# One DMA for all row groups of an unscaled weight, and the gate lookups written at the head of each chunk, in a fused two-layer transformer kernel

## The chip, the cores and the metric

The kernel runs on all 8 cores of one Trainium2 chip. Each core works on two of the 16 sequences (4,096 tokens) with its own copy of the weights, and no core talks to another. The metric is the device time in microseconds of the slowest core for one execution of the whole program.

## What is computed

Two layers on an input of 16 x 2048 x 1024. Each adds an attention-like part and a feed-forward part to the normalised input's residual:

```python
xn = _layernorm(x)
x = x + _L0_attn_ref(xn, ...) + _L0_ffn_ref(xn, ...)     # layer 0
xn = _layernorm(x)
x = x + _L1_attn_ref(xn, ...) + _L1_ffn_ref(xn, ...)     # layer 1
```

The part on which this change bears most is layer 0's feed-forward, a mixture of 16 experts of which the two best count per token, and two shared experts:

```python
s = softmax(einsum('bsd,ed->bse', u, centroids) + expert_biases)
topk_vals, topk_idx = top_k(s, 2)
g_topk = sum(one_hot(topk_idx, 16) * topk_vals[..., None], axis=-2)
xe = einsum('bsd,eod->bseo', u, Wr) + br              # Wr: 16 x 1024 x 1024
routed = einsum('bse,bseo->bso', g_topk, xe)
shared = (einsum('bsd,eod->bso', u, Ws) + sum(bs, axis=0)) / 2
return u + routed + shared
```

## The kernel before

All activations of a core stay in SBUF: `xs` (the residual) and `xn` (the normalised input), each 128 partitions x 8 groups `kg` x 4,096 tokens in bf16. Tokens are worked off in 8 chunks of 512. The program runs in four stages with a fence between them: layer norm and layer 0's attention part (to about 836 us), the experts (gates from 836 to 972, the 16 routed experts to about 3626, the shared ones to about 3966), layer norm with layer 1's feed-forward, and layer 1's attention from about 4453 us on.

A small planner (`Prog.add`) keeps one list of instructions per engine, in the order in which they are added. An instruction waits for the last writer of what it reads, and for the last writer and all readers of what it writes. Two DMAs that write the same resource therefore follow each other: the second is issued only when the first has landed. Each engine runs its own list in order and does not wait for the other engines' lists but through these dependencies. On each queue at most 6 DMAs are in flight (`NLANES`).

`load_w` (line 282) fetches a weight of `kgs` x 128 rows and `M` columns. Without a scale it issues on GpSimd's queue one DMA per group of 128 rows (line 287). They read float32 and write bf16, and all of them write the one resource `dest_res`. With a scale (the shared experts) it loads through a staging buffer and GpSimd multiplies (line 304). It is called for `wq_b`, `w0_b`, `w2_b` and `w1_b` of layer 0's attention (40 DMAs), for `wr_b` of the routed experts (8 for each of 16 experts), and for `wo_b` of layer 1's attention (2 in each of 8 head groups).

The experts' loop (`phase_moe`) takes the routed experts in 8 pairs `p`. `wr_b` has two slots, one for each expert of a pair, each with a resource of its own. For a pair and a chunk:

- the gate rows of both experts are looked up from `gT` into `grow` by two small DMAs on ScalarE's queue (line 687 for chunk 0, line 720 for the next chunk; the latter are written after the matmuls of the expert),
- each gate row is spread over 128 partitions by a matmul of TensorE (line 691) into PSUM and cast to `gbs` by VectorE (line 695),
- VectorE multiplies `xn` with `gbs` to `su`, 8 products for each expert (line 701),
- TensorE does 64 matmuls for expert slot 0 and then 64 for slot 1, 8 output blocks of 8 (line 713), both into the same 8 PSUM banks,
- VectorE adds each bank to `xs` (line 731).

So the 64 matmuls of slot 0 in chunk 7 of a pair are the last readers of slot 0's weights, and the loads of the next pair's slot 0 can start when they have ended; the same holds for slot 1, 64 matmuls later.

Of the kernel before, what the change touches and what calls it, by code (L numbers as in the profile page):

```python
# [15 lines left out]
TC = 512  # L16
NCH = T // TC
# [163 lines left out]
class KB:  # L181
# [100 lines left out]
    def load_w(self, dram2d, dest, dest_res, kgs, M, dest_kg0=0, scale=None, tag=""):  # L282
        P = self.P
        if scale is None:
            for kg in range(kgs):
                src = dram2d[kg * 128:(kg + 1) * 128, :]
                P.add("gpsimd", lambda e, src=src, kg=kg: e.dma_start(  # L287
                    out=dest[:, dest_kg0 + kg, 0:M], in_=src),
                    writes=(dest_res,), dma=True)
            return  # L290
        nchunk = (M + 255) // 256
        si = 0
        for kg in range(kgs):
            for cc in range(nchunk):
                c0 = cc * 256
                c1 = min(M, c0 + 256)
                slot = si % 2
                si += 1
                src = dram2d[kg * 128:(kg + 1) * 128, c0:c1]
                P.add("sync", lambda e, src=src, slot=slot, w=c1 - c0:  # L300
                      e.dma_start(out=self.stg[:, slot, 0:w], in_=src),
                      writes=(self.stg_r[slot],), dma=True)
                P.add("gpsimd", lambda e, kg=kg, c0=c0, c1=c1, slot=slot:
                      e.tensor_scalar(out=dest[:, dest_kg0 + kg, c0:c1],  # L304
                                      in0=self.stg[:, slot, 0:c1 - c0],
                                      scalar1=scale, scalar2=None, op0=ALU.mult),
                      reads=(self.stg_r[slot],), writes=(dest_res,))
# [297 lines left out]
    def phase_moe(self):  # L605
        nc, P = self.nc, self.P
# [4 lines left out]
        gT, gT_r = self.tile("gT", [16, T], BF16, NCH)  # L611
# [3 lines left out]
        grow, grow_r = self.tile("grow", [1, 2, 512], BF16, 2)  # L615
        for ch in range(NCH):
            for tt in range(TC // 128):
# [9 lines left out]
                    reads=(self.cent_r[0],) + tuple(self.xn_r[kg][ch] for kg in range(G)), writes=(self.pb_r[bS],))  # L627
                def gate_math(e, bS=bS, s_i=s_i):
# [6 lines left out]
                      writes=(self.sq16_r[s_i], self.col1_r[2 * s_i], self.col1_r[2 * s_i + 1]))  # L635
                P.add("scalar", lambda e, s_i=s_i: e.activation(
                    out=self.sq16[:, s_i, :], in_=self.sq16[:, s_i, :], func=AF.Exp,
                    bias=self.col1[:, 2 * s_i:2 * s_i + 1], scale=1.0),
                    reads=(self.sq16_r[s_i], self.col1_r[2 * s_i]), writes=(self.sq16_r[s_i],))
                def gate_math2(e, s_i=s_i):  # L640
# [24 lines left out]
                      writes=(self.sq16_r[s_i], self.col1_r[2 * s_i], self.col1_r[2 * s_i + 1],  # L665
                              self.fstg_r[0]))
                P.add("tensor", lambda e, s_i=s_i, bT=bT: e.matmul(
                    out=self.pb[bT][0:16, 0:128], lhsT=self.sq16[:, s_i, :], rhs=self.ident[:],
                    start=True, stop=True, is_transpose=True),
                    reads=(self.sq16_r[s_i], self.ident_r[0]), writes=(self.pb_r[bT],))  # L670
                P.add("scalar", lambda e, bT=bT, tsl=tsl: e.copy(
                    out=gT[:, tsl], in_=self.pb[bT][0:16, 0:128]),
                    reads=(self.pb_r[bT],), writes=(gT_r[ch],))
        for p in range(9):
            shared = (p == 8)
            for i, eidx in enumerate((2 * p, 2 * p + 1) if not shared else (0, 1)):
                src = wrap[eidx] if not shared else wsap[eidx]
                self.load_w(src, wr_b[:, i, :, :], wr_rs[i], G, 1024,
                            scale=None if not shared else 0.5)
            for ch in range(NCH):  # L680
                c0 = ch * TC
                cs = slice(c0, c0 + TC)
                if not shared:
                    if ch == 0:
                        for i in range(2):
                            eidx = 2 * p + i
                            P.add("scalar", lambda e, eidx=eidx, cs=cs, i=i: e.dma_start(
                                out=grow[:, i, :], in_=gT[eidx:eidx + 1, cs]),
                                reads=(gT_r[ch],), writes=(grow_r[i],), dma=True)
                    for i in range(2):  # L690
                        P.add("tensor", lambda e, i=i: e.matmul(
                            out=self.pb[6][:], lhsT=self.ones_row_bf[:], rhs=grow[:, i, :],
                            start=True, stop=True),
                            reads=(grow_r[i], self.orb_r[0]), writes=(self.pb_r[6],))
                        P.add("vector", lambda e, i=i: e.tensor_copy(out=gbs[:, i, :], in_=self.pb[6][:]),
                              reads=(self.pb_r[6],), writes=(gbs_r[i],))
                for i in range(2):
                    eidx = 2 * p + i
                    if not shared:
                        for kg in range(G):  # L700
                            P.add("vector", lambda e, kg=kg, cs=cs, i=i: e.tensor_tensor(  # L701
                                out=su[:, i, kg, :], in0=self.xn[:, kg, cs], in1=gbs[:, i, :], op=ALU.mult),
                                reads=(self.xn_r[kg][ch], gbs_r[i]), writes=(su_r[i],))
                        rd = lambda kg, cs, i=i: su[:, i, kg, :]
                    else:
                        rd = lambda kg, cs: self.xn[:, kg, cs]
                        rhs_res = None
                    for ob in range(8):
                        first = (i == 0)
                        last = (i == 1)  # L710
                        rres = (su_r[i],) if not shared else tuple(self.xn_r[kg][ch] for kg in range(G))
                        P.add("tensor", lambda e, i=i, ob=ob, cs=cs, rd=rd, first=first, last=last: [
                            e.matmul(out=self.pb[ob][:], lhsT=wr_b[:, i, kg, ob * 128:(ob + 1) * 128],  # L713
                                     rhs=rd(kg, cs), start=(first and kg == 0), stop=(last and kg == G - 1))
                            for kg in range(G)][-1],
                            reads=(wr_rs[i],) + rres, writes=(self.pb_r[ob],))
                    if not shared and ch + 1 < NCH:
                        eidx = 2 * p + i
                        ncs = slice((ch + 1) * TC, (ch + 2) * TC)
                        P.add("scalar", lambda e, eidx=eidx, ncs=ncs, i=i: e.dma_start(  # L720
                            out=grow[:, i, :], in_=gT[eidx:eidx + 1, ncs]),
                            reads=(gT_r[ch + 1],), writes=(grow_r[i],), dma=True)
                if shared:
                    for ob in range(8):
                        P.add("tensor", lambda e, ob=ob, cs=cs: e.matmul(
                            out=self.pb[ob][:], lhsT=self.br_b[:, ob * 128:(ob + 1) * 128],
                            rhs=gT[:, cs], start=False, stop=False, skip_group_check=True),
                            reads=(self.br_r[0], gT_r[ch]), writes=(self.pb_r[ob],))
                for ob in range(8):
                    if not shared:  # L730
                        P.add("vector", lambda e, ob=ob, cs=cs: e.tensor_tensor(  # L731
                            out=self.xs[:, ob, cs], in0=self.xs[:, ob, cs], in1=self.pb[ob][:], op=ALU.add),
                            reads=(self.xs_r[ob][ch], self.pb_r[ob]), writes=(self.xs_r[ob][ch],))
                    else:
                        fs = ob % 2
                        P.add("vector", lambda e, ob=ob, cs=cs, fs=fs: e.scalar_tensor_tensor(
                            out=self.fstg[:, fs, :], in0=self.pb[ob][:], scalar=self.bsh[:, ob:ob + 1],
                            in1=self.xn[:, ob, cs], op0=ALU.add, op1=ALU.add),
                            reads=(self.pb_r[ob], self.bsh_r[0], self.xn_r[ob][ch]), writes=(self.fstg_r[fs],))
                        P.add("vector", lambda e, ob=ob, cs=cs, fs=fs: e.tensor_tensor(  # L740
                            out=self.xs[:, ob, cs], in0=self.xs[:, ob, cs], in1=self.fstg[:, fs, :], op=ALU.add),
                            reads=(self.xs_r[ob][ch], self.fstg_r[fs]), writes=(self.xs_r[ob][ch],))
# [453 lines left out]
```

How the kernel before makes its waits and increments, by code:

```python
            def fnop(eng, e=e, snap=snap, prog=self):  # L106
                for l, v in enumerate(prog._lane_totals(snap)):
                    if v:
                        eng.wait_ge(prog._dma_sems[e][l], v)
                eng.drain()
                return eng.nop()
# [26 lines left out]
                def body(eng):  # L138
# [5 lines left out]
                            eng.drain()  # L144
                            drained = last_seq
                        for w in op.waits:
                            if w[0] == "dma":
                                key = ("d", w[1], w[2]); v = w[3]
                                sem = prog._dma_sems[w[1]][w[2]]
                            else:
                                key = ("e", w[1]); v = w[2].rank
                                sem = prog._eng_sems[w[1]]
                            if waited.get(key, 0) < v:
                                eng.wait_ge(sem, v)
                                waited[key] = v
                        if op.dma and op.throttle:
                            key = ("d", e, op.lane)
                            if waited.get(key, 0) < op.throttle:
                                eng.wait_ge(prog._dma_sems[e][op.lane], op.throttle)
                                waited[key] = op.throttle
                        inst = op.fn(eng)
                        if op.dma:
                            inst.then_inc(prog._dma_sems[e][op.lane], 16)
                        elif op.marked:
                            inst.then_inc(prog._eng_sems[e], 1)
```

## Time and profile before

| | us |
|---|---|
| median of the runs shown (2) | 7613.38 |
| fastest, slowest | 7575.85, 7650.91 |
| the profiled execution | 7625.76 |
| its span on core 7, the slowest | 7624.2 |
| spans of the other cores | 7566.0 to 7615.2 |

The profile is one execution of the program. "Idle before, releaser" in it is the time that an engine sat idle before an instruction and what ended it. The granted clock (PEclk) is the share of TensorE's full clock that the chip granted in a stretch.

### The profile page before, as it was taken

How to read it: one execution, taken by the hardware profiler on the slowest of the kernel's cores; microseconds unless marked ns; L12 is line 12 of the kernel's file. 1: busy time of each engine (PE TensorE's matmuls, PEld its weight loads, DVE VectorE, ACT ScalarE, POOL GpSimd, SP SyncE). 2: the span in 40 equal slices, each digit the busy share in tenths (PEclk: the TensorE clock that was granted, in tenths of full speed). 3: DMA queues.
4: the chain of work that ended last, by engine and by line, in shares of the span. 5: the costliest groups of instructions: out<-in, count | busy, mean ns of one | idle time of the engine just before them, and what ended most of it. 6: DMA issues, size and time to landing. Idle time of an engine off the chain costs nothing.

```text
span 7624.2 us, 65676 instructions; the slowest of 8 cores (7566.0 to 7624.2 us)
## 1 busy us (share of the span) xinstructions
PE 5390.8 (71%) x20280; PEld 2034.4 (27%) x20280; DVE 2216.1 (29%) x3840; ACT 2248.4 (29%) x3457; POOL 274.1 (4%) x482
## 2 busy tenths in 40 slices
PE   4567376868777686867783747777777777777776
PEld 0122132323233232323330222222222222222221
DVE  5534432323332233323247620202020202020211
ACT  2233200000000000000001126565656565656565
POOL 1000000000000000001100000000000000000000
PEclk9877678888888887888775767888888888888887
DMA  5000101010100101010001000000000000000101
GB/s 72 1 1 1 24 1 22 1 22 1 23 10 13 23 1 22 1 22 18 26 6 39 1 11 1 12 1 12 1 12 1 12 1 12 1 12 1 48 8 45
DMA packets 76490, 101.99 MB, mean 13 GB/s; under 512 B 13668, under 2 KB 50532, under 8 KB 74100
## 3 DMA queue, kind: packets, MB, share of 16 engines
q0 software_dynamic: 59824, 80.83, 6.8%
q1 hardware_dynamic: 12228, 16.80, 0.7%
q8 instruction: 172, 2.82, 0.2%
q14 instruction: 170, 1.39, 0.1%
q10 hardware_dynamic: 4096, 0.14, 0.0%
HBM read 144.86 MB, written 16.78 MB: 21 GB/s over the span
## 4 chain that ended last, share of the span: by engine, by line
PE 55%; ACT 13%; DVE 10%; DMA 9%; issue 6%; ACTq 3%; DVEq 2%; POOLq 0%; POOL 0%; SPq 0%
PE pbH L713 26%; ACT sexp L1030 6%; DMA wr_b<-WrT 6%; PE pbH L1020 6%; PE pbH L1037 4%; PE pbH L921 3%; PE pbH L1000 3%; ACTq L144 2%; DVE su L701 2%; PE pbH L976 2%; PE pbH L940 2%; PE pbH L523 2%; PE pbH L802 1%; DVEq L144 1%; PE pbH L1053 1%
## 5 line engine op out<-in xcount | busy, mean ns | idle before, releaser
L713 PE MATMUL pbH<-su,wr_b 128*128 128x512 bf16 x8192 | 1952.2, 404 | 546.0 <-DVE su L701 273.9
L713 PEld LDWEIGHTS pbH<-su,wr_b 128*128 128x128 bf16 x8192 | 836.6, 103 | 1649.9 <-issue 817.4
L1030 ACT ACTIVATE sexp<-pbH 128x1024 bf16<-128x1024 f32 x1024 | 1014.4, 1024 | 274.5 <-PE pbH L1037 244.2
L426 ACT ACTIVATE lnsq<-xs 128x512 bf16<-128x512 bf16 x128 | 80.5, 629 | 3205.5 <-DVEq L111 2981.0
L1020 PE MATMUL pbH<-qaug,kaug 65*128 65x512 bf16 x2048 | 738.1, 455 | 232.3 <-ACT sexp L1030 231.1
L731 DVE TENSOR_TENSOR xs<-xs,pbH 128x512 bf16<-128x512 bf16 x512 | 352.3, 688 | 1651.4 <-PE pbH L713 1651.4
L1037 PE MATMUL pbH<-sexp,vaug 128*65 128x512 bf16 x2048 | 686.1, 419 | 43.9 <-ACT sexp L1030 43.9
L1007 DVE TENSOR_TENSOR ohb<-pbH,rbs 64x512 bf16<-64x512 f32 x128 | 87.4, 683 | 1775.6 <-ACT rbs L1004 1771.7
L701 DVE TENSOR_TENSOR su<-xn,gbs 128x512 bf16<-128x512 bf16 x1024 | 429.3, 424 | 69.9 <-issue 3.4
L1020 PEld LDWEIGHTS pbH<-qaug,kaug 65*128 65x128 bf16 x2048 | 164.7, 106 | 754.2 <-issue 752.7
L1037 PEld LDWEIGHTS pbH<-sexp,vaug 128*65 128x65 bf16 x2048 | 240.8, 122 | 362.4 <-issue 205.8
L1000 PE MATMUL pbH<-rbrow,ones_row_f 1*64 1x512 f32 x256 | 194.5, 850 | 200.1 <-ACT rbrow L996 200.1
L713 PE MATMUL pbH<-xn,wr_b 128*128 128x512 bf16 x1024 | 258.6, 422 | 73.9 <-POOL wr_b L304 39.3
L921 PE MATMUL pbH<-xn,wqk_b 128*64 128x512 bf16 x1024 | 257.9, 403 | 52.9 <-DMA wqk_b<-wqkv 52.9
L976 PE MATMUL pbH<-xn,wqk_b 128*64 128x512 bf16 x1024 | 288.7, 439 | 0.0
L1053 PE MATMUL pbH<-ohb,wo_b 128*128 128x512 bf16 x512 | 166.2, 417 | 44.5 <-DVE xs L1058 34.2
L906 DVE TENSOR_REDUCE maxk<-srow 1x1 f32<-1x512 f32 x128 | 86.3, 674 | 380.7 <-ACT srow L903 380.7
L963 DVE TENSOR_SCALAR srow<-srow,maxk 1x512 f32<-1x512 f32 x128 | 61.1, 477 | 451.2 <-ACT srow L960 451.2
L925 ACT CAST kaug<-pbH 64x512 bf16<-64x512 f32 x128 | 74.1, 579 | 391.6 <-DVE kaug L888 246.8
L880 POOL DMA_DIRECT2D wqk_b<-wqkv x128 | 68.8, 538 | 3084.7 <-PE pbH L976 2057.6
L1058 DVE TENSOR_TENSOR xs<-xs,pbH 128x512 bf16<-128x512 bf16 x256 | 168.9, 687 | 36.4 <-PE pbH L1053 34.3
L287 POOL DMA_DIRECT2D wr_b<-WrT x128 | 67.5, 528 | 3084.7 <-PE pbH L713 1947.5
(167 smaller groups left out, 4308.6 us busy)
## 6 DMA issues: line engine op xcount, KB each, us to landing
wr_b<-WrT POOLq DMA_DIRECT2D x128, 256.0 KB, 4.0
out<-xs POOLq DMA_DIRECT2D x16, 1024.0 KB, 13.1
xs<-xT POOLq DMA_DIRECT2D x16, 512.0 KB, 17.9
stg<-WsT SPq DMA_DIRECT2D x64, 128.0 KB, 2.2
wfstg<-wfT SPq DMA_DIRECT2D x16, 512.0 KB, 3.8
wqk_b<-wqkv POOLq DMA_DIRECT2D x128, 64.0 KB, 2.4
wv_b<-wqkv POOLq DMA_DIRECT2D x64, 64.0 KB, 2.4
wo_b<-wout POOLq DMA_DIRECT2D x16, 256.0 KB, 4.0
```

The costliest lines, as they stand in the source:

```text
L144: eng.drain()
L701: P.add("vector", lambda e, kg=kg, cs=cs, i=i: e.tensor_tensor(out=su[:, i, kg, :], in0=self.xn[:, kg, cs], in1=gbs[:, i, :], op=ALU.mult) ...
L713: e.matmul(out=self.pb[ob][:], lhsT=wr_b[:, i, kg, ob * 128:(ob + 1) * 128], rhs=rd(kg, cs), start=(first and kg == 0), stop=(last and kg ...
L731: P.add("vector", lambda e, ob=ob, cs=cs: e.tensor_tensor(out=self.xs[:, ob, cs], in0=self.xs[:, ob, cs], in1=self.pb[ob][:], op=ALU.add), ...
L921: e.matmul(out=self.pb[bK][0:64, :], lhsT=wqk_b[:, kg, 256 + 64 * h:256 + 64 * h + 64], rhs=self.xn[:, kg, cs], start=(kg == 0), stop=(kg ...
L976: e.matmul(out=self.pb[bQ][0:64, :], lhsT=wqk_b[:, kg, 64 * h:64 * h + 64], rhs=self.xn[:, kg, ics], start=(kg == 0), stop=(kg == G - 1))
L1000: P.add("tensor", lambda e, ic=ic: e.matmul(out=self.pb[2][0:64, :], lhsT=self.ones_row_f32[0:1, 0:64], rhs=rbrow[:, 0, :], start=True, st ...
L1020: P.add("tensor", lambda e, h=h, jb=jb, bb=bb, half=half, ic=ic: e.matmul(out=self.pb[bb + half][:], lhsT=kaug[:, h, jb * 128:(jb + 1) * 128],
L1030: P.add("scalar", lambda e, s=s, bb=bb: e.activation(out=sexp[:, s, :], in_=self.pbH[bb // 2][:, 0:1024], func=AF.Exp), reads=(self.pb_r[b ...
L1037: P.add("tensor", lambda e, h=h, jb=jb, s=s, half=half, bO=bO: e.matmul(out=self.pb[bO][0:65, :], lhsT=vaug[:, jb, h, :], rhs=sexp[:, s, h ...
L1053: e.matmul(out=self.pb[bk][:], lhsT=wo_b[:, kg, ob * 128:(ob + 1) * 128], rhs=ohb[:, kg, ic, :], start=(kg == 0), stop=(kg == 1))
L1058: P.add("vector", lambda e, ob=ob, ics=ics, bk=bk, ic=ic: e.tensor_tensor(out=self.xs[:, ob, ics], in0=self.xs[:, ob, ics], in1=self.pb[bk ...
```

## The change

`load_w` without a scale issues one DMA for all `kgs` groups, whose source is the weight's rows rearranged so that the partition comes first, then the group, then the column. The destination is the same part of the same tile. This goes for all of its callers.

In `phase_moe` the two lookups of `grow` for a chunk are added in the loop over the pair's experts, each ahead of the matmul that spreads it, in each chunk. The ones for the next chunk, which were added after the matmuls of an expert, are gone. The number of lookups, their sizes and their queue are as before.

```diff
         if scale is None:
-            for kg in range(kgs):
-                src = dram2d[kg * 128:(kg + 1) * 128, :]
-                P.add("gpsimd", lambda e, src=src, kg=kg: e.dma_start(
-                    out=dest[:, dest_kg0 + kg, 0:M], in_=src),
-                    writes=(dest_res,), dma=True)
+            src = dram2d[0:kgs * 128, 0:M].rearrange("(kg p) m -> p kg m", p=128)
+            P.add("gpsimd", lambda e, src=src: e.dma_start(
+                out=dest[:, dest_kg0:dest_kg0 + kgs, 0:M], in_=src),
+                writes=(dest_res,), dma=True)
             return
...
                 if not shared:
-                    if ch == 0:
-                        for i in range(2):
-                            eidx = 2 * p + i
-                            P.add("scalar", lambda e, eidx=eidx, cs=cs, i=i: e.dma_start(
-                                out=grow[:, i, :], in_=gT[eidx:eidx + 1, cs]),
-                                reads=(gT_r[ch],), writes=(grow_r[i],), dma=True)
                     for i in range(2):
+                        eidx = 2 * p + i
+                        P.add("scalar", lambda e, eidx=eidx, cs=cs, i=i: e.dma_start(
+                            out=grow[:, i, :], in_=gT[eidx:eidx + 1, cs]),
+                            reads=(gT_r[ch],), writes=(grow_r[i],), dma=True)
                         P.add("tensor", lambda e, i=i: e.matmul(
...
-                    if not shared and ch + 1 < NCH:
-                        eidx = 2 * p + i
-                        ncs = slice((ch + 1) * TC, (ch + 2) * TC)
-                        P.add("scalar", lambda e, eidx=eidx, ncs=ncs, i=i: e.dma_start(
-                            out=grow[:, i, :], in_=gT[eidx:eidx + 1, ncs]),
-                            reads=(gT_r[ch + 1],), writes=(grow_r[i],), dma=True)
```

## Rows read from the trace of the kernel before

**Rows 1.** The page: busy time by engine, and the chain that ended last by line.

```profile
PE 5390.8 (71%) x20280; PEld 2034.4 (27%) x20280; DVE 2216.1 (29%) x3840; ACT 2248.4 (29%) x3457; POOL 274.1 (4%) x482
...
PE pbH L713 26%; ACT sexp L1030 6%; DMA wr_b<-WrT 6%; PE pbH L1020 6%; PE pbH L1037 4%; PE pbH L921 3%; PE pbH L1000 3%; ACTq L144 2%; DVE su L701 2%; PE pbH L976 2%; PE pbH L940 2%; PE pbH L523 2%; PE pbH L802 1%; DVEq L144 1%; PE pbH L1053 1%
```

**Rows 2.** Waits, 972 to 3626 us: who for whom, us, times, longest.

```profile
POOL wr_b L287 <- DMA wr_b<-WrT: 395.4, 97, 4.8
PE pbH L713 <- DVE su L701: 273.9, 57, 5.1
PE pbH L713 <- DMA wr_b<-WrT: 272.2, 14, 23.1
```

**Rows 3.** Line 287, all loads: who waited for it, us, times.

```profile
  PE pbH L713: 272.2, 14
...
  POOL out L411: 1.8, 1
```

**Rows 4.** Timeline, first change of pair: start, duration us, engine, what, [idle before].

```profile
1259.66 15.70 PE L713 MATMUL pbH<-su,wr_b 128*128 128x512 bf16 x72
...
1262.09 0.53 POOL L287 DMA_DIRECT2D wr_b<-WrT  x1 [358.59 <-PE pbH L713]
...
1276.90 0.37 PE L691 MATMUL pbH<-grow,ones_row_bf 1*128 1x512 bf16 x1 [1.23 <-DVE gbs L695]
...
1285.23 0.53 POOL L287 DMA_DIRECT2D wr_b<-WrT  x1 [4.34 <-DMA wr_b<-WrT]
...
1298.66 16.13 PE L713 MATMUL pbH<-su,wr_b 128*128 128x512 bf16 x64 [21.39 <-DMA wr_b<-WrT]
...
1332.04 15.71 PE L713 MATMUL pbH<-su,wr_b 128*128 128x512 bf16 x64 [17.25 <-DMA wr_b<-WrT]
```

**Rows 5.** Timeline, TensorE: chunks without a wait for weights.

```profile
1015.91 35.04 PE L713 MATMUL pbH<-su,wr_b 128*128 128x512 bf16 x128 [4.78 <-DVE su L701]
...
3452.64 29.07 PE L713 MATMUL pbH<-su,wr_b 128*128 128x512 bf16 x128 [4.78 <-DVE su L701]
...
3562.14 30.62 PE L713 MATMUL pbH<-su,wr_b 128*128 128x512 bf16 x128 [4.77 <-DVE su L701]
```

**Rows 6.** Windows: us, engines' busy time, granted clock, DMA share, GB/s.

```profile
1262.10:1298.60 36.50, 13.95 (x64) 5.99 (x62) 13.42 (x26) 0.00 (x0) 4.74 (x9) 0.71 0.44 63
1285.20:1289.50 4.30, 0.00 (x0) 0.00 (x0) 0.46 (x2) 0.00 (x0) 0.53 (x1) 0.50 0.40 61
...
7.60:44.30 36.70, 6.25 (x11) 0.87 (x11) 0.00 (x0) 4.83 (x7) 6.35 (x13) 1.00 1.02 164
```

**Rows 7.** DMA issues: what, count, KB each, median us to landing.

```profile
wr_b<-WrT POOLq DMA_DIRECT2D x128, 256.0 KB, 4.0
...
cent_b<-centT POOLq DMA_DIRECT2D x1, 32.0 KB, 4.0
br_b<-brr POOLq DMA_DIRECT2D x1, 32.0 KB, 3.3
```

**Rows 8.** Timeline, TensorE: third change (core 7); last chunk (core 5).

```profile
1961.06 16.92 PE L713 MATMUL pbH<-su,wr_b 128*128 128x512 bf16 x64 [21.10 <-DMA wr_b<-WrT]
1993.96 15.84 PE L713 MATMUL pbH<-su,wr_b 128*128 128x512 bf16 x64 [15.98 <-DMA wr_b<-WrT]
...
3586.66 34.75 PE L713 MATMUL pbH<-su,wr_b 128*128 128x512 bf16 x128 [4.77 <-DVE su L701]
```

**Rows 9.** Timeline: a grouped load, the last load and first matmul of layer 0.

```profile
3.10 1.06 POOL L319 DMA_DIRECT2D cent_b<-centT  x1
...
162.35 0.53 POOL L287 DMA_DIRECT2D w_b<-w1T  x1 [2.41 <-DMA w_b<-w1T]
...
228.70 3.60 PE L523 MATMUL pbH<-xn,wq_b 128*128 128x512 bf16 x8
```

**Rows 10.** Timeline: the first broadcast matmul, and lookups at a pair change.

```profile
971.89 0.58 PE L691 MATMUL pbH<-grow,ones_row_bf 1*128 1x512 bf16 x1 [1.99 <-DMA grow<-gT]
...
1275.76 2.10 ACTq L720 DMA_DIRECT2D grow<-gT  x2
```

## The prediction

> **What bounds the kernel now.** I read the head of the page first, then the groups by line, the waits of the expert stage, the timeline at one change of an expert pair, and last the DMA side of that spot.
>
> TensorE is busy for 71% of the span and is the largest share of the chain that ended last; line 713, the experts' matmuls, holds 26% of it and the expert weights' loads 6% [rows 1]. So the expert stage is TensorE work with stalls in it, and the stalls are what a change of loads can move.
>
> The waits of 972 to 3626 us name them [rows 2]. At 57 starts of a chunk TensorE waits for VectorE's scaled inputs (273.9 us, 4.8 each). At the 7 changes of a pair it waits twice, 14 times in all and 272.2 us, for the weights' DMA. GpSimd meanwhile spends 395.4 us in 97 waits for its own weight DMAs: each of the eight loads of one expert waits for the one before, since all write one resource. Of everything that the lines of `load_w` load, TensorE waits for `wr_b` alone [rows 3]; outside the queue's own line the next waiter is `out` L411, with 1.8 us.
>
> The timeline of the first change shows the order [rows 4]. Slot 0 is free and its first load goes out at 1262.09. Slot 1's matmuls end at 1259.66 + 15.70 = 1275.36. The eight loads go out about 4.6 us apart (4.0 to landing, 0.53 on GpSimd) and the last lands by 1298.6, 36.5 us after the first went out. TensorE, after its second broadcast matmul (ended 1277.27), idles 21.39 us. It works off slot 0 (64 matmuls, 16.13 us), and idles 17.25 us more, for slot 1's loads.
>
> **The merged loads at a pair change.** Set t = 0 at 1262.09. Without any weight wait TensorE would resume as at every chunk, 4.78 us after the second broadcast: at 1282.05, t = 20.0. Slot 1's load can go out when its matmuls have ended, about 1276.0 (0.6 for the semaphore and queue, an estimate), t = 13.9; it is needed when slot 0 is worked off, a half chunk of 15.2 us (half of a usual 30.4, the mean between the two shown and their likes [rows 5]) after the resumption, at t = 35.2.
>
> The trace has no DMA of this size and form, so I bound its landing T:
> - The engines' own work. While the small loads run, the DMA share is 0.44 over 36.5 us with 63 GB/s, which is 16.1 us of work for 2.3 MB, or 8.8 loads of 0.262 MB; that is 1.83 us each. [rows 6]; I take 1.85. Of the 4.0 us to landing [rows 7], 2.15 are then fixed. One load of all eight: T = 2.15 + 8 x 1.85 = 17.0 us.
> - Below: the input's load keeps all engines full on all cores at once (share 1.02) and moves 164 GB/s [rows 6]; 2.10 MB would take 12.8 us, T = 15.0. Its rows are twice as long.
> - Above: no overlap at all within the DMA, 8 x 4.0 = 32 us.
>
> I take 17.0: it is from loads of the same rows and types. With T = 17.0 slot 0 is there 3.0 us before TensorE can resume. Slot 1's data, if it queues wholly behind slot 0's, is there at 17.0 + 14.8 = 31.8, which is 3.4 us before it is needed. Both DMA waits go. In general, with T = 2.15 + W and the second behind the first, what stays per change is 2T - 37.35 us as soon as T is over 18.7 (slot 0: T - 20.0; slot 1: 2T - 2.15 - (T + 15.2)).
>
> What is late next is the VectorE chain that is late at every chunk: 7 x 4.8 = 33.6 us of the 272.2 stay. Gain: 272.2 - 33.6 = 238.6 us.
>
> The Trainium skill (DMA: Bandwidth & Descriptors, section Anatomy of one DMA) gives 2.0 us plus the bytes at 436 GB/s. By it, as an estimate, 4.19 MB read would land after 11.6 us, and the sum would be the same, as it is also under 20.
>
> **The restart.** After a long stall TensorE is at the low clock: at the pair change the granted clock of 1262.1 to 1298.6 is 0.71 and of 1285.2 to 1289.5, all stall, 0.50, the 1.2 GHz level [rows 6]. A chunk cut in two by the DMA waits takes 32.76 us at one change (16.92 + 15.84) [rows 8]; the seven changes give 31.0 to 32.8, in the mean 31.8. The seven uncut chunks of the last pair take 29.1 to 30.7, in the mean 30.2; the fourth and the seventh are shown [rows 5]. So 1.6 us x 7 = 11 us more come back.
>
> **The other merged loads.** `wq_b`, `w0_b`, `w2_b`, `w1_b`: their last small load is issued at 162.35 and the first matmul that reads any of them starts at 228.70 [rows 9]; TensorE is in the layer norm until then. Gain 0; without that cover `wq_b` alone would gain by the same prices 8 x 4.0 - 17.0 = 15 us. `wo_b` goes from two loads to one, with no TensorE wait on it before [rows 3]. The first pair's experts load under the gating; the 14 waits for `wr_b` are all at the 7 changes, none at the start [rows 2], so this is 0 too. The shared experts take the scaled branch, which is not edited. On GpSimd 184 issues of this line become 37, 0.53 us each [rows 4], off the path. Against that stands a longer issue: the one DMA with 8 x 128 rows, `cent_b`, held GpSimd 1.06 us instead of 0.53 [rows 9]. 0.5 us more before slot 0 is inside the 3.0 us of slack.
>
> **The moved lookups of `grow`.** In the text they now stand before the matmul that reads them, and the prefetch seems lost. But what counts is the order on ScalarE's queue and the dependencies. The order on that queue is before: expert 0 and 1 of chunk 0, then of chunk 1, and so on; it is the same after. Each still depends on its `gT` chunk and on the earlier broadcast that read its slot, both unchanged, and ScalarE has nothing else in this loop. In the trace the two lookups of line 720 for the next chunk go out at 1275.76 [rows 10], though they are written after this chunk's matmuls, of which the first starts at 1298.66 [rows 4]. The queue runs ahead of the text. I cost it at 0. If the cover were gone: 1.99 us, the one wait seen at the very first chunk [rows 10], at 64 chunks, 127 us.
>
> **Sum.** 7625.8 us (the profiled execution; its span is 7624.2) - 238.6 - 11 = 7376. The median of the runs shown is 7613.4, 12.4 lower: 7613.4 - 250 = **7363 us**.
>
> **Rivals.**
> - *The big DMA is no faster than eight small ones.* T = 32, then 2 x 32 - 37.35 = 26.7 us stay per change, against 34.1 of before beyond the 4.8: 52 us gained, 7561. For it: nothing in the trace shows one DMA with many groups and many bytes. Against it: in the small loads the engines idle 56% of the time, and the input's load fills them. 5%.
> - *The clock gives it back.* Chunks exist that run at a lower rate: core 5's last pair ends with five of 33.5 to 34.8 us, of which the last is shown, and core 7's second chunk took 35.04 where others take 30.4 [rows 5, 8]. With the long stalls gone, more cores of a die are dense together. If half of the 64 chunks took 3.6 us more, 115 us are lost: 7478. Against it: chunks keep their 4.8 us gap, and seven of the eight pairs show none of these on core 7. 5%. The Trainium skill (TensorE: Matmul & The Clock Gate, its part on the clock gate) has this as a limit on a die with three cores in dense matmuls, at 13/16 of the clock. By that rule a longer stay there is what this rival would be; the trace shows it in a few chunks only.
> - *The lookups do lose their prefetch.* 7363 + 127 = 7490. 2%.
> - *Slower: the merged DMA runs on few of the 16 engines*, since its source now has a dimension of 8 outside the columns. On 4 engines W = 59, T = 61, per change 85 us stay against 34: 7 x 51 = 357 us more, 7970. It decides from T = 35.7 on (2T - 37.35 = 34.1), by 2% from 46.6. For it: `cent_b`, of this pattern, landed in 4.0 us with 32 KB where `br_b` took 3.3 [rows 7]. Against it: with so few engines its 1024 rows would have shown more than 0.7 us. The Trainium skill (SBUF — State Buffer, the box on DVE blocking DMA) has another way to a long T: descriptors can't be written while VectorE holds the shared port. What stands in rows is that the load issued at 1280.36, amid VectorE's 16 products, was waited for 4.34 us, as elsewhere [rows 4]. 3%.
>
> **Numbers.** Forecast 85%, the rivals 15%. Two per cent, about what a measurement of this kernel can tell, is 152 us, so faster means under 7461: that is the forecast and nothing else, 0.85. Same: 0.12. Slower: 0.03. The time is faster than 7461 as long as T stays under 25.7 (98 us may be lost, 14.0 per change). Range: below, the fastest run before, 7575.9, less 250 and less 8 for the two slow chunks of the first pair (4 us each over 30.4), 7318. Above, T = 25.7, 7461, which also holds the slowest run before less 250 (7401) and most of the clock's case.
>
> **What would show it.** Two issues of `wr_b` per pair instead of 16, landing in 15 to 20 us. TensorE's waits for `wr_b` in the stage near 0, its waits for L701 up from 57 to 64. Chunks at a pair change of 29 to 31 us. Lookups of `grow` still issued within a us of the broadcast. The start of L523 within some us of 228.70. I am wrong if the landing is over 25 us, if TensorE waits for `grow` at each chunk, or if chunks of 33 us and more become usual.

## The result and the profile after

The changed kernel takes 7350.0 us in the median (7323.2 to 7484.3, 11 runs). Measured beside it, the kernel before takes 7637.8 (7552.3 to 7686.8, 10 runs). The ratio is 0.967, with a 95% interval of 0.962 to 0.971: 3.3% faster. In some executions of either kernel the cores of a die run longer at a lower granted clock, and the ratios are worked out from the others. The profiled execution's span is 7327.3 us on core 2, its slowest; all eight cores lie between 7313 and 7327.

The waits of the expert stage after, 945 to 3700 us (who for whom, us in total, times, longest); beside [rows 2] they are the main reading. The first four rows are of core 2, the slowest, the last is of core 7:

```profile
PE pbH L710 <- DVE su L698: 312.4, 64, 5.3
PE pbH L688 <- DVE gbs L692: 85.3, 64, 1.5
DVE gbs L692 <- PE pbH L688: 50.7, 65, 3.2
PE pbH L710 <- POOL wr_b L303: 39.8, 1, 39.8
...
PE pbH L710 <- DVE su L698: 307.3, 64, 5.1
```

No wait of TensorE for a routed expert's weights is left, where there were 14 with 272.2 us. Its waits for VectorE's scaled inputs went from 57 to 64: each pair change now has the stall that every chunk has. The 39.8 us are for the shared experts, whose loads were not touched.

The waits for the inputs come to 312.4 us on cores 2 and 4 and to 307.2 to 307.4 on the six others. The difference is one of the records: on cores 2 and 4 the trace holds 8025 of the routed experts' 8192 matmuls, on the others all. Where the record of a chunk's first matmul is missing, the idle time before the chunk is given as 5.15 us instead of 4.78 (4 of the 64 are over 5 us on the complete cores too, before as after). Before, core 7's trace was complete, so 307.3 is the figure to set beside its 273.9.

The first pair change after, in the timeline, beside [rows 4]:

```profile
1245.18 0.87 POOL L286 DMA_DIRECT2D wr_b<-WrT  x1 [419.88 <-PE pbH L710]
...
1259.05 0.87 POOL L286 DMA_DIRECT2D wr_b<-WrT  x1 [13.00 <-PE pbH L688]
...
1265.24 4.43 PE L710 MATMUL pbH<-su,wr_b 128*128 128x512 bf16 x10 [4.78 <-DVE su L698]
1269.89 26.08 PE L710 MATMUL pbH<-su,wr_b 128*128 128x512 bf16 x115 [0.22 <-issue]
```

One issue for each slot, 13.9 us apart, and TensorE resumes after the usual 4.78 us, where it idled 21.39 and then 17.25 (the records of 3 of the chunk's 128 matmuls are missing). The list of DMA issues (count, KB each, median us to landing) gives the landing that had to be estimated:

```profile
wr_b<-WrT POOLq DMA_DIRECT2D x16, 2048.0 KB, 16.7
...
wq_b<-wqT POOLq DMA_DIRECT2D x1, 2048.0 KB, 29.5
```

Over the seven changes and eight cores slot 0's load lands 13.4 to 17.8 us after it went out, and slot 1's 28.9 to 32.9 us after slot 0's went out, where 17.0 and 31.8 had been worked out.

The DMA engines are busy while one lands (window of the same change: us, busy times of PE, PEld, DVE, ACT and POOL, granted clock, DMA share, GB/s), with a share of 0.94, against a share of 0.44 before [rows 6]:

```profile
1245.20:1260.00 14.80, 13.51 (x62) 5.88 (x61) 6.10 (x9) 0.00 (x0) 1.72 (x2) 1.00 0.94 127
```

**Where the two profiled spans part.** They differ by 296.9 us, more than the medians say. Cut at instructions that both have, in the slowest core of each:

| stretch | before, core 7 | after, core 2 | change |
|---|---|---|---|
| start to layer 0's first projection | 228.7 | 228.5 | 0 |
| layer 0's attention and the gates | 743.2 | 730.8 | -12.4 |
| routed experts (first broadcast to first shared matmul) | 2660.2 | 2431.4 | -228.8 |
| shared experts to the first matmul of layer 1's attention | 867.6 | 834.6 | -33.0 |
| layer 1's attention, store | 3124.5 | 3102.0 | -22.5 |

The ends of the expert stage are the rows below, before (core 7) and after (core 2) and after's first broadcast; before's is in [rows 10].

```profile
3632.09 8.21 PE L713 MATMUL pbH<-xn,wr_b 128*128 128x512 bf16 x26 [39.34 <-POOL wr_b L304]
```

```profile
959.27 0.58 PE L688 MATMUL pbH<-grow,ones_row_bf 1*128 1x512 bf16 x1 [1.97 <-DMA grow<-gT]
...
3390.66 9.51 PE L710 MATMUL pbH<-xn,wr_b 128*128 128x512 bf16 x34 [39.85 <-POOL wr_b L303]
```

Only the expert stage is the change's. The other 68 us are clock: the same instructions ran at a higher granted clock, as the windows over the attention of layer 0 and over the stretch after the experts show, 0.78 and 0.68 before, 0.82 and 0.71 after:

```profile
228.70:836.00 607.30, 405.64 (x1473) 135.10 (x1473) 250.73 (x312) 181.78 (x295) 0.00 (x0) 0.78 0.00 1
...
3632.00:4500.00 868.00, 535.92 (x1845) 191.23 (x1846) 435.96 (x550) 90.84 (x145) 40.36 (x57) 0.68 0.07 17
```

```profile
228.50:823.00 594.50, 383.29 (x1442) 130.06 (x1470) 250.53 (x312) 181.68 (x295) 0.00 (x0) 0.82 0.00 1
...
3391.00:4225.00 834.00, 497.15 (x1812) 182.50 (x1842) 435.95 (x550) 90.63 (x145) 40.67 (x57) 0.71 0.07 17
```

Cores 2 and 3 of the kernel before already had the short form of the second stretch (731.4 and 729.9 us), so it belongs to an execution and a core, not to the kernel. The fastest runs of both, 7552.3 and 7323.2, differ by 229.1, about what the expert stage lost. In what follows I therefore compare that stage over the eight cores of a profile, beside the ratios.

### The profile page after: what moved, and what is told of

Read it like the earlier page. It is cut to its first block, busy times and chain, and to the rows that moved or that the text cites. A ratio compares the mean times of both kernels' runs of the same rounds, so it can differ in the third digit from the quotient of the medians.

```text
span 7327.3 us, 65137 instructions; the slowest of 8 cores (7313.3 to 7327.3 us)
## 1 busy us (share of the span) xinstructions
PE 5289.2 (72%) x20035; PEld 2013.8 (27%) x20280; DVE 2221.5 (30%) x3840; ACT 2243.4 (31%) x3457; POOL 206.9 (3%) x335
## 4 chain that ended last, share of the span: by engine, by line
PE 59%; ACT 14%; DVE 12%; issue 6%; ACTq 3%; DMA 3%; DVEq 2%; POOLq 0%; POOL 0%; SPq 0%
PE pbH L710 29%; ACT sexp L1021 6%; PE pbH L1011 6%; PE pbH L1028 4%; PE pbH L912 3%; PE pbH L991 3%; DVE su L698 3%; ACTq L144 3%; PE pbH L967 2%; PE pbH L931 2%; DVEq L144 2%; PE pbH L522 2%; PE pbH L793 2%; DVE xs L1049 1%; ACT rbrow L987 1%
## 5 line engine op out<-in xcount | busy, mean ns | idle before, releaser
L710 PE MATMUL pbH<-su,wr_b 128*128 128x512 bf16 x8025 | 1939.2, 404 | 322.5 <-DVE su L698 312.4
L710 PE MATMUL pbH<-xn,wr_b 128*128 128x512 bf16 x1003 | 224.3, 383 | 77.2 <-POOL wr_b L303 39.8
L967 PEld LDWEIGHTS pbH<-xn,wqk_b 128*64 128x64 bf16 x1024 | 120.9, 126 | 178.0 <-issue 115.6
L912 PEld LDWEIGHTS pbH<-xn,wqk_b 128*64 128x64 bf16 x1024 | 108.8, 114 | 175.5 <-issue 93.4
## 6 DMA issues: line engine op xcount, KB each, us to landing
wr_b<-WrT POOLq DMA_DIRECT2D x16, 2048.0 KB, 16.7
out<-xs POOLq DMA_DIRECT2D x16, 1024.0 KB, 13.9
```

The source lines that it names most:

```text
L912: e.matmul(out=self.pb[bK][0:64, :], lhsT=wqk_b[:, kg, 256 + 64 * h:256 + 64 * h + 64], rhs=self.xn[:, kg, cs], start=(kg == 0), stop=(kg ...
L967: e.matmul(out=self.pb[bQ][0:64, :], lhsT=wqk_b[:, kg, 64 * h:64 * h + 64], rhs=self.xn[:, kg, ics], start=(kg == 0), stop=(kg == G - 1))
```

## The experiments

The length of the expert stage, from the first broadcast matmul to the first matmul of the shared experts, is worked out from the timelines of the cores; "chunk" is the mean distance of the first broadcasts of two chunks, pair changes over 45 us left out. The executions of the kernel before had a median of 7638 us beside the changed kernel and of 7561 beside the next four rows, and 7601 and 7613 beside the others, so ratios of different measurements compare only to some tenths of a per cent.

| kernel | stage, us (8 cores) | chunk, us | ratio to before, 95% |
|---|---|---|---|
| before | 2647 to 2674 | 36.9 to 37.4 | 1 |
| changed | 2421 to 2431 | 37.2 to 37.4 | 0.967 (0.962 to 0.971) |
| merged loads alone | 2397 to 2400 | 36.9 | 0.967 (0.963 to 0.971) |
| lookups alone | 2666 to 2681 | 37.3 to 37.4 | 1.0038 (1.0011 to 1.0066) |
| only the routed weights merged | 2419 to 2433 | 37.2 to 37.4 | 0.968 (0.964 to 0.972) |
| no reloads | 2419 to 2432 | 37.2 to 37.4 | 0.969 (0.966 to 0.973) |
| two chained DMAs | 2425 to 2435 | 37.3 to 37.4 | too few runs |
| four chained DMAs | 2493 to 2505 | 37.3 to 37.5 | 0.984 (0.977 to 0.992) |
| merged load issued twice | 2593 to 2634 | 37.3 to 38.0 | too few runs |
| eight DMAs, unchained | 2419 to 2488 | 37.2 to 38.3 | 0.970 (0.960 to 0.980) |
| lookups late | 2463 to 2485 | 37.9 to 38.3 | no interval |
| waits for DMAs first | 2399 to 2401 (6 cores), 2418, 2420 | 36.9, 37.2 | 0.965 (0.955 to 0.974) |
| first product | 2215 to 2223 | 34.1 | 0.940 (0.934 to 0.946) |
| first product, shared merged | 2180 to 2187 | 34.1 | 0.931 (0.924 to 0.939) |

The theory is the prediction's: the chain of eight landings made the two waits at a pair change, they are gone as soon as an expert lands within about 20 us, and the rest of the change does nothing. The rivals are that the lookups or the other merged loads are a part of it, and that the size of the DMAs, not the chain, is what counts.

**The two halves of the change.** First the merged loads with the lookups as before:

```diff
-            for kg in range(kgs):
...
+            src = dram2d[0:kgs * 128, 0:M].rearrange("(kg p) m -> p kg m", p=128)
...
```

> The kernel before with the merged loads alone; the lookups of grow are written as before. Theory (the merged expert loads are the whole of the gain, the moved lookups change nothing): the same time as the changed kernel, ratio to the kernel before 0.962 to 0.971, TensorE's wait for wr_b 0 and its waits for the scaled inputs 64. Rival (the lookups at the head of the chunk are a part of the gain, or cost something): the ratio is off 0.9666 by the part of the lookups, and TensorE's waits at the broadcast matmuls differ from the changed kernel's 85.3 us.

The ratio is the forecast's, but the interval is too wide for what the trace shows: the stage is shorter than the changed kernel's on every core, by 26 us in the mean, and the fastest runs differ by 25 us (7298.4 and 7323.2). The wait at the broadcasts is 78.2 us where the changed kernel has 85.3:

```profile
PE pbH L712 <- DVE su L700: 312.4, 64, 5.3
PE pbH L690 <- DVE gbs L694: 78.2, 64, 1.3
```

So the rival holds in its second form: the lookups cost something. Then the lookups alone, with the loads of before:

> The kernel before with the lookups alone moved to the head of each chunk. Theory: the order on ScalarE's queue and its dependencies are the same, so 1.00 of the kernel before within the measurement, lookups issued within a us of the broadcast matmul that frees them, no wait of TensorE for grow but the first one of 2 us. Rival (prefetch lost): TensorE waits about 2.0 us for grow at each of 64 chunks, 127 us more, ratio 1.017.

Slower by 0.38%, about 29 us, with an interval that does not hold 1. The stage agrees, 2675 us in the mean, if it is set beside the two cores of the kernel before that came to it as early as most do here: 2647 and 2651 on cores 2 and 3. The prefetch is not lost. TensorE waits for `grow` once, as before, and the lookups still go out at once. The wait at the broadcasts is again 85 us:

```profile
PE pbH L711 <- DMA wr_b<-WrT: 273.6, 14, 22.6
PE pbH L689 <- DVE gbs L693: 85.0, 64, 1.4
...
PE pbH L689 <- DMA grow<-gT: 2.0, 1, 2.0
```

At the broadcasts this program differs from the one before in one respect: the order in which the second of them waits. The planner emits waits in the order in which the instructions waited for were added. Before, a chunk's lookup (added in the chunk before) came ahead of the cast of the other expert; now that cast is added first, and the second broadcast waits for VectorE and then, for a DMA that has long landed, once more. The next run puts waits for DMAs first, in `Prog.add`, for every instruction of the program:

```diff
+        op.waits.sort(key=lambda w: w[0] == "eng")
```

> The changed kernel, and the planner emits an instruction's waits for DMAs ahead of its waits for engines. With the lookups at the head of a chunk, the second broadcast matmul's two waits stand in the order VectorE's cast, then the DMA (long landed); with the merged loads alone they stand the other way round. Theory (that order is the whole of the 26 us by which the expert stage of the changed kernel is longer than with the merged loads alone): TensorE's wait at the broadcasts is 78 us instead of 85, chunks at 36.9 us instead of 37.3, the expert stage 2400 us, the same time as the merged loads alone, ratio 0.963 to 0.967. Rival (the place of the lookups costs through something else, their landing for example): the stage stays at 2425 us.

On six of eight cores the stage is 2399 to 2401 us, that of the merged loads alone; the other two (2418 and 2420) had the lower clock from the start, 0.71 on core 6 for 0.76 on core 0 from 228 us to the end of the gates. The ratio, 0.965 (0.955 to 0.974), is too wide to tell 25 us; the stage and the waits do. On cores 0 to 3 the other stages are as long as in the changed kernel. Core 0's waits:

```profile
PE pbH L711 <- DVE su L699: 307.4, 64, 5.1
...
PE pbH L689 <- DVE gbs L693: 78.3, 64, 1.3
```

The direct cost is 7 us (64 times 0.11). The other 18 us are in the chunk's matmuls, 30.44 us a chunk for 30.16. Four chunks in a row on core 0 with the merged loads alone, then three of the changed kernel (start, duration; the broadcasts between them left out):

```profile
1369.82 30.63 PE L712 MATMUL pbH<-su,wr_b 128*128 128x512 bf16 x128 [4.78 <-DVE su L700]
...
1407.14 30.74 PE L712 MATMUL pbH<-su,wr_b 128*128 128x512 bf16 x128 [4.77 <-DVE su L700]
...
1444.57 29.11 PE L712 MATMUL pbH<-su,wr_b 128*128 128x512 bf16 x128 [4.78 <-DVE su L700]
...
1480.37 29.98 PE L712 MATMUL pbH<-su,wr_b 128*128 128x512 bf16 x128 [4.78 <-DVE su L700]
```

```profile
1672.20 30.69 PE L710 MATMUL pbH<-su,wr_b 128*128 128x512 bf16 x128 [4.78 <-DVE su L698]
...
1709.68 30.72 PE L710 MATMUL pbH<-su,wr_b 128*128 128x512 bf16 x128 [4.77 <-DVE su L698]
...
1747.20 30.74 PE L710 MATMUL pbH<-su,wr_b 128*128 128x512 bf16 x128 [4.77 <-DVE su L698]
```

After each stall a chunk's first matmuls start 0.43 us apart, at a granted clock of 0.50, and the rest 0.216 us apart, at 1.00. A chunk of 29.1 us has 6 matmuls of the first kind, one of 30.7 has 14. Here are the stall and the two parts of the chunk at 1709.68, on core 0 (columns as in the window above):

```profile
1704.90:1709.60 4.70, 0.01 (x1) 0.00 (x0) 4.06 (x10) 0.00 (x0) 0.00 (x0) 0.56 0.00 0
1709.70:1715.30 5.60, 5.60 (x14) 2.03 (x15) 3.15 (x8) 0.00 (x0) 0.00 (x0) 0.50 0.00 0
1716.00:1740.00 24.00, 24.00 (x113) 10.88 (x111) 4.81 (x7) 0.00 (x0) 0.00 (x0) 1.00 0.00 1
```

With the merged loads alone the lengths repeat in fives (29.1, 30.0, 30.4, 30.6, 30.7), so 12 of core 0's 64 chunks are short ones of 29.1. In the changed kernel many chunks of 30.7 follow each other, 37.5 us apart, and 5 are short. That makes 12.7 matmuls at the low clock in a chunk for 11.3, and 1.4 times 0.21 us times 64 is 19 us: the 18 us are the clock's.

**The other merged loads.** `load_w` keeps one DMA for each group except for `wr_b`:

> The changed kernel with one DMA for each expert's weights, but the other unscaled weights (layer 0's attention, layer 1's output) one DMA for each group again. Theory: those loads are behind other work, so the same as the changed kernel, ratio 0.962 to 0.971, and the first matmul of layer 0's attention starts at 228 us as in both. Rival (the other loads gain some of it, since layer 0's attention stage was 12 us shorter in the changed kernel's profile): that stage is again 607 us long from its first matmul to the gates, and the ratio is 0.968 or more.

The stage before the experts is 731 to 732 us and layer 0's first projection starts at 227 to 228 us, as in the changed kernel. The expert stage is the changed kernel's too, and from layer 1's attention on both take 3100 to 3102 us. The other loads' merging does nothing; the rival's 12 us were clock. Its other sign, a ratio of 0.968 or more, came true (0.9681), but beside a median of 7561 us for the kernel before and not 7638, and it decides nothing.

**No load at all at a pair change.** The first pair's weights serve all eight pairs.

```diff
+                if not shared and p > 0:
+                    continue
```

> The changed kernel with the first pair's expert weights used for all eight pairs; the 14 later expert loads are left out, so the routed part is computed with the wrong experts. It shows what a change of pair would cost with no load at all. Theory (both loads are wholly behind work now): the same as the changed kernel within its interval, ratio 0.962 to 0.971, the expert stage within 3 us of its 2431 us. Rival (the bulk loads still cost something that no wait for them shows, by contention or by TensorE's slower reads): the expert stage is 10 us or more shorter.

The stage is 2419 to 2432 us against 2421 to 2431, with the same mean, 2425. The merged loads are wholly behind work: 29 MB moved beside dense matmuls cost nothing that shows.

**How late an expert may land.** The merged load of an expert was cut in chained pieces, of four groups here and of two (`step = 2`) in the next run, or issued twice:

```diff
+            step = 4 if tag == "moe" else kgs
+            for k0 in range(0, kgs, step):
+                src = dram2d[k0 * 128:(k0 + step) * 128, 0:M].rearrange("(kg p) m -> p kg m", p=128)
...
```

> The changed kernel with each expert's weights in two chained DMAs of four groups. T = 2 x (2.15 + 7.4) = 19.1 us. Theory: slot 0 is there in 19.1, before the 20.0 at which TensorE can resume, and slot 1 is at the edge, 2 x 19.1 - 37.35 = 0.9 us per change, 6 us in all: TensorE's wait for wr_b under 10 us beyond the usual, ratio about 0.967. Rival (chained loads cost in themselves): 40 us or more come back.

On the slowest core (4, its records complete) TensorE waits 23.9 us for `wr_b` at 6 places and 293.1 for the inputs at 61; beside the changed kernel's 307.3 that is 9.7 us more. 6 were expected. Four of the eight cores have no wait for `wr_b` at all.

> The changed kernel with each expert's weights in four chained DMAs of two groups. With 2.15 us fixed and 1.85 us for each group an expert lands T = 4 x (2.15 + 3.7) = 23.4 us after its first issue. Theory (waits at a pair change follow 2T - 37.35 beyond the usual 4.8 us): 9.5 us per change, 66 us in all, of which slot 0 has 3.4 and slot 1 6.1 per change; ratio about 0.9666 + 66 / 7613 = 0.975. Rival (the chaining, not the landing time, is what costs: as soon as loads are chained the gain is mostly gone): more than 150 us of the 239 come back, ratio 0.986 or more.

```profile
PE pbH L712 <- DVE su L700: 274.0, 57, 5.1
PE pbH L712 <- DMA wr_b<-WrT: 95.8, 14, 12.2
```

These are of core 2, whose trace is complete here: 62.5 us more than the 307.3 of the changed kernel, and 73 in the stage's mean; 66 were expected. The sum fits, its split does not: slot 0 waits 4 to 7 us a change beyond the usual for the 3.4 expected, slot 1 3 to 5 us for 6.1. Four landings of 5.4 us in a chain do it; two of 10.1 hardly do. The ratio, 0.984 (0.977 to 0.992), lies above the forecast's 0.975 and its interval holds the rival's 0.986, but cores 0 to 3 of the profile ran at a granted clock of 0.81 for the 0.83 of the others; the waits, 62 us and not the rival's 150, decide.

```diff
+                for _ in range(1 if (shared or p == 0) else 2):
```

> The changed kernel with each expert's merged load of pairs 1 to 7 issued twice into the same slot, the second chained behind the first, so that an expert lands after T = 2 x 16.7 = 33.4 us. The waits at a change by the rule 2T - 37.35 are 29.5 us (slot 0: 13.4, slot 1: 16.1), 206 us in all, which is most of the 239 of the kernel before. Theory (only the landing time of the expert's last byte counts, whatever it is made of): the expert stage is 2425 + 206 = 2631 us and TensorE waits for wr_b at all 14 places. Rival (the double traffic costs more, since it keeps the engines busy): over 2670 us.

```profile
PE pbH L711 <- DVE su L699: 273.9, 57, 5.1
PE pbH L711 <- DMA wr_b<-WrT: 195.8, 14, 18.0
```

162 us more in the waits (beside 307.3), where 206 were expected; 190 in the mean of the stages, of which a part is clock, since the cores ran at 0.80 to 0.81 for the changed kernel's 0.83 over the whole program. Slot 0's waits are nearly as worked out: 16.8 to 18.0 us on this core with the usual 4.8 in them, so 12 to 13 for 13.4. Slot 1's are shorter, 9.5 to 11.5 for 16.1: its first load goes out one us after slot 0's second, so the rule 2T - 37.35, which puts the second wholly behind the first, is an upper bound there. The rival (a stage of over 2670) is refuted, the theory's size is a quarter too large.

**Size or chain.** Eight DMAs of 256 KB again, each with a resource of its own; the matmuls wait for all eight:

```diff
...
+                        writes=(dest_res[kg],), dma=True)
```

> The changed kernel with eight DMAs of 256 KB for each expert again, but each with a resource of its own, so that none waits for the one before; up to six are in flight. Theory (the chain of landings cost the time, not the size of the DMAs): the engines are kept busy, all eight land in 8 x 1.85 + 2.15 = 17 us plus some issue time, TensorE waits for no expert load, the same as the changed kernel, ratio 0.962 to 0.971. Rival (small DMAs are slower in themselves): the eight take over 20 us and TensorE waits for wr_b at most changes.

Eight go out within 8 us (start, duration, on GpSimd), and the last lands 17.0 us after the first went out:

```profile
1261.47 3.32 POOL L288 DMA_DIRECT2D wr_b<-WrT  x6 [398.09 <-PE pbH L722]
1266.73 0.53 POOL L288 DMA_DIRECT2D wr_b<-WrT  x1 [1.94 <-DMA wr_b<-WrT]
1269.08 0.53 POOL L288 DMA_DIRECT2D wr_b<-WrT  x1 [1.81 <-DMA wr_b<-WrT]
```

Where the clock was the higher (cores 2 to 5, 0.87 to 0.88 in the stage) the stage is 2419 to 2429 us, the changed kernel's. The other four take 2460 to 2488, with 0.85 on core 0 and 0.86 on core 6. Even on the slowest TensorE waits only 24.3 us for `wr_b`, 5 times, with the usual stall in it: with the 288.2 us at the other 59 chunk starts that is 312.5, what the changed kernel's core 2 has with as many records missing. The small DMAs together were as fast as the large one; waiting for each landing was what cost.

**A lookup that is really late.** Each lookup waits for the last expert matmul of the chunk before:

```diff
-                            reads=(gT_r[ch],), writes=(grow_r[i],), dma=True)
+                            reads=(gT_r[ch], self.pb_r[7]), writes=(grow_r[i],), dma=True)
```

> The changed kernel with each lookup of grow made to wait for the last expert matmul of the chunk before, so that its prefetch is really lost. Theory: TensorE waits for grow at 64 chunks for about 2.0 us each (landing 1.6 and the issue), and the second lookup, issued 0.5 us later on the same queue, is there in time: 127 us more than the changed kernel, ratio 0.983. Rival (something else at the head of a chunk, as VectorE's last addition, covers the lookup): under 40 us, ratio under 0.972.

The wait is there, 135.2 us at 66 places on core 5, the slowest, but the stage grows by 64 us only on that core and by 47 in the mean. That is neither the 127 of the theory nor under the rival's 40. At the broadcasts 19 us of the wait for VectorE are gone; the rest is in the matmuls, which take 29.5 us a chunk instead of 30.4:

```profile
PE pbH L688 <- DMA grow<-gT: 135.2, 66, 5.5
PE pbH L688 <- DVE gbs L692: 65.8, 62, 1.4
```

```profile
1505.20 29.15 PE L710 MATMUL pbH<-su,wr_b 128*128 128x512 bf16 x128 [4.78 <-DVE su L698]
...
1542.76 29.14 PE L710 MATMUL pbH<-su,wr_b 128*128 128x512 bf16 x128 [4.77 <-DVE su L698]
```

These two are 37.56 us apart, as the chunks of 30.7 us in the changed kernel are: the head of a chunk is 1.6 us longer, its matmuls 1.6 us shorter. Core 5's chunks have 8.2 matmuls at the low clock in the mean; 0.9 us a chunk is 57 us given back over 64 chunks.

**What is late now.** With the loads away, the head of each chunk is the largest stall. Slot 0's matmuls were made to go group by group, each waiting for its own product of VectorE:

```diff
+                    if not shared and i == 0:
+                        for kg in range(G):
+                            for ob in range(8):
+                                P.add("tensor", lambda e, ...: e.matmul(
+                                    out=self.pb[ob][:], lhsT=wr_b[:, 0, kg, ob * 128:(ob + 1) * 128],
+                                    rhs=rd(kg, cs), start=(kg == 0), stop=False),
+                                    reads=(wr_rs[0], su_g[0][kg]), writes=(self.pb_r[ob],))
```

> The changed kernel with the waits for DMAs first, and in each chunk slot 0's 64 matmuls go group by group (one matmul into each of the 8 banks, then the next group), each waiting only for its own product of VectorE. The 4.8 us wait for the scaled inputs at the head of each chunk holds eight products of 0.485 us; TensorE would wait for the first alone, 4.8 - 7 x 0.485 = 1.4 us, and each group gives it 1.9 us of work. Theory: 3.4 us x 64 = 217 us less than with the waits alone, the expert stage 2400 - 217 = 2183 us, ratio 0.936. Rival (the clock takes part of it back, as it did with a tenth of a us at the broadcasts: matmuls of a chunk at the lower rate of 33.5 us instead of 30.3): the stage is 2183 + 64 x 3.2 = 2390 us, and the granted clock of the stage falls from 0.88 to about 0.81.

```profile
PE pbH L690 <- DVE gbs L694: 94.5, 64, 1.8
PE pbH L710 <- DVE su L700: 93.6, 64, 1.5
```

The wait falls from 307.4 to 93.6 us, 213.8 for the 217 expected. The stage is 2215 to 2223, about 181 us less than with the waits alone, 36 short of the forecast: 16 us of the difference stand at the broadcasts (94.5 for 78.3), the rest in the matmuls, 30.4 us a chunk for 30.2. The ratio is 0.940 for 0.936. The clock's rival is wrong: the granted clock of the stage is 0.90.

> As the run with the first product, and the shared experts' weights are loaded by one DMA each as well; their factor of one half goes into VectorE's last step, and the routed bias is doubled once to make up for it. Before, TensorE waits 39.8 us for GpSimd's scaled copy of slot 0 and 35.9 for slot 1. Theory: slot 0's load, 16.7 us, has slot 1's 15 us of work in front of it, so 1 to 3 us of wait stay, and slot 1's has about 15 as well: 70 us less than the run without it, ratio 0.927. Rival (the loads of the shared experts are late, since the change to them has no broadcast or product chain in front): TensorE waits over 20 us for wr_b there, and under 55 us are gained.

The one wait for a shared expert's weights is 3.7 us, where 1 to 3 and another 15 were expected, and the stretch from there to layer 1's attention is 795 to 798 us instead of 833 to 838. The first shared matmul also comes about 34 us earlier in the stage. Together this gains 75 us (7045.9 for 7120.9 in the fastest runs), for 70 expected:

```profile
3166.17 30.48 PE L723 MATMUL pbH<-xn,wr_b 128*128 128x512 bf16 x128 [3.69 <-DMA wr_b<-WsT]
```

This version is the fastest, 0.931 of the kernel before.

## Why the prediction was right, and where it was not

The forecast was 7363 us and 3.3% faster; 7350 and 3.3% were measured. That close a match is in part luck. The kernel before ran at a lower granted clock in its profile (0.81 to 0.82 over the program, for 0.83 after), in stages too that the change leaves alone, and this added to the measured gain. Between the fastest runs the change gains 229 us, 3.0%. The merged loads alone gain 253 us between fastest runs (7551.1 and 7298.4), for 250 forecast, and the lookups take about 25 back. By its steps:

- **The landing of a merged load**: 17.0 us from the engines' work of small loads, 16.7 measured. The alternative ends, 15.0 and 32, were not needed. The prediction's other estimate, 11.6 us for the bytes read, of which it makes no term, is 5 us short.
- **Both waits for weights go**: 272.2 us to none. Shown by the rows and by the kernel without reloads, which is no faster. What a late landing costs was borne out in its sum at two and four DMAs (10 and 62 us for 6 and 66); at twice the load it is an upper bound (162 for 206).
- **The stall that stays**: 33.6 us expected, 307.3 - 273.9 = 33.4 found, on cores with complete records.
- **The restart**: chunks at a pair change take 30.4 us in the mean on core 7, for 31.8 there before; 1.4 us each for the 1.6 assumed.
- **The other merged loads**: 0, as forecast. `wq_b` took 29.5 us to land, going out while the last loads of the input were still on their way, and TensorE did not wait for it.
- **The moved lookups**: costed at 0, and this is the step that failed. The reasoning on the queue was right (same order, same dependencies, same issue), but it stopped at which waits there are and left out the order in which one instruction takes them. It costs about 26 us, 7 directly and 18 by the clock. The sum came out all the same: the stage goes from 2660 us in the mean to 2425, 235 less, and the clock of the other stages adds to it (12.4, 33.0 and 22.5 us in the table). Beside cores 2 and 3 of before (2647 and 2651) the merged loads alone bring 250 us in the stage and the whole change 224.
- **The rivals**: the chunk whose DMA is no faster, the one on few engines and the lost prefetch are refuted by the landing time and by the lookups' rows. The clock did act, but by a sixth of what that rival put on it (18 us for 115), and through another part of the change; no chunk of the changed kernel's profile takes 33 us or more, on any core.

Open stays why the chunks settle at 37.5 us apart with the longer head, while with a head 0.1 us shorter they fall back to a short chunk after every fourth. The rows show that the number of matmuls at the low clock makes the difference, no run tells what sets that number.

## What to carry to other kernels

When several DMAs fill one tile, look whether each waits for the landing of the one before; if so, the fixed part of each landing (2.15 us here, the prediction's estimate) is on the path, and one DMA or separate resources remove them alike. Work out from the work behind which the load hides how late it may land (here 20 us), and stop there. And when an edit moves only the order in which a planner sees things, compare the waits of single instructions too, and let the one that comes last be the last that is waited for.

## What the hardware showed that I had not expected

- **The order of two waits.** A matmul that waits for VectorE first and for a DMA already landed second starts 0.11 us later than with the order turned round: 1.33 us of idle time before the second broadcast instead of 1.23, 64 times.
- **A stall at the head of a chunk is in part paid back by its matmuls.** The same 128 matmuls after a stall of the same 4.78 us take 29.1 to 30.7 us, since 6 to 14 of them run at the 1.2 GHz level (granted clock 0.50) before the rest run at 2.4 GHz (1.00). In the changed kernel most chunks take 30.7 us and are 37.5 us apart; with the late lookups, whose head is 1.6 us longer, most take 29.1 to 29.4 and about half are 37.5 us apart as well; with the first product alone waited for, long rows of chunks are 34.13 us apart to 0.01. So a tenth of a us at the head of a chunk cost 0.4 a chunk, and about 2 us there gave 0.9 back. The Trainium skill (TensorE: Matmul & The Clock Gate, its part on the clock gate) says that the point at which the clock comes back varies from run to run, because what decides it does not start anew with the kernel; the trace agrees in that the low clock's part changes from chunk to chunk at an equal stall.
